# Merging edges within one chunk of 128, with the scatter-adds of a step one after the other

**Profiler page.** The page is one execution under the profiler, slowest core; times in us unless marked ns, Lnnn a source line. Parts: engine busy times, 40 slices in busy tenths (PEclk is TensorE's granted clock), DMA queues, the critical chain, the costliest instruction groups (busy, mean ns, idle before and its releaser), DMA issues.

```text
span 1328.0 us, 25866 instructions
## 1 busy us (share of the span) xinstructions
PE 1277.4 (96%) x7662; PEld 1125.6 (85%) x7662; DVE 1157.4 (87%) x2538; ACT 979.6 (74%) x1703; POOL 507.9 (38%) x528
## 2 busy tenths in 40 slices
PE   6999999999999999999999999999899899999991
PEld 5888888888888888888888888888888788888881
DVE  4888888888889999999999999999778688888882
ACT  5887878787887887888788788788666456566661
POOL 0000000000000565665555565555231667767754
PEclk9999999999999999999999999999999899999996
DMA  9467776677653777877778768766433344344421
GB/s 290 166 245 239 277 253 244 245 253 276 242 196 141 226 205 218 244 200 230 228 202 238 217 204 249 209 193 177 164 119 109 101 119 142 126 144 130 144 80 47
DMA packets 94157, 256.70 MB, mean 193 GB/s; under 512 B 17054, under 2 KB 31128, under 8 KB 81732
## 3 DMA queue, kind: packets, MB, share of 16 engines
q1 hardware_dynamic: 63288, 207.28, 44.7%
q0 software_dynamic: 30816, 48.78, 16.7%
HBM read 116.43 MB, written 142.03 MB: 195 GB/s over the span
## 4 chain that ended last, share of the span: by engine, by line
PE 89%; DMA 4%; issue 2%; DVE 1%; ACT 1%; POOL 1%; SPq 0%; POOLq 0%; DVEq 0%
PE z L874 53%; PE z L915 24%; PE xT L842 9%; PE xT L929 3%; DMA xin<-in_x_dram 2%; DMA out_dram<-y 2%; POOL out_dram L533 1%; DMA out_dram<-y,out_at 1%; DVE h_lo L645 1%; ACT h_hi L563 0%; ACT z L565 0%; DVE y L809 0%; ACT x_hi L555 0%; POOL aggr L510 0%; DMA aggr<-aggr_table,aggr_from 0%
## 5 line engine op out<-in xcount | busy, mean ns | idle before, releaser
L563 ACT ACTIVATE h_hi<-z,bias 128x512 fp32r<-128x512 f32 (+1 forms) x492 | 339.1, 689 | 202.6 <-PE z L874 195.6
L565 ACT ACTIVATE z<-z,bias 128x512 f32<-128x512 f32 (+1 forms) x492 | 324.2, 659 | 0.0
L645 DVE TENSOR_TENSOR h_lo<-z,h_hi 128x1024 fp32r<-128x1024 f32 (+1 forms) x246 | 296.8, 1207 | 6.1 <-ACT z L565 6.1
L637 DVE TENSOR_TENSOR x_lo<-xT,x_hi 128x1024 fp32r<-128x1024 f32 (+1 forms) x122 | 148.3, 1216 | 80.2 <-ACT x_hi L555 78.5
L495 POOL DMA_INDIRECT aggr_table<-sums,add_at x98 | 167.3, 1707 | 114.5 <-DMA aggr_table<-sums,add_at 72.9
L915 PE MATMUL z<-hi_w,h_hi 128*128 128x256 f32 (+1 forms) x980 | 199.2, 284 | 2.1 <-DVE y L809 2.1
L915 PE MATMUL z<-hi_w,h_lo 128*128 128x256 f32 (+1 forms) x980 | 197.0, 282 | 0.0
L915 PE MATMUL z<-lo_w,h_hi 128*128 128x256 f32 (+1 forms) x980 | 196.9, 282 | 0.0
L617 ACT ACTIVATE y<-y,minus_mean,rstd 128x256 f32<-128x256 f32 (+1 forms) x344 | 182.9, 595 | 1.1 <-DVE minus_mean L760 1.1
L814 DVE BATCH_NORM_STATS2 stats<-y 128x6 f32<-128x256 f32 (+1 forms) x490 | 172.2, 414 | 6.1
L915 PEld LDWEIGHTS z<-hi_w,h_hi 128*128 128x128 f32 (+1 forms) x980 | 159.6, 190 | 12.2 <-issue 2.2
(11 more groups left out here) (82 smaller groups left out, 2047.6 us busy)
## 6 DMA issues: line engine op xcount, KB each, us to landing
aggr_table<-zeros SPq DMA_DIRECT2D x40, 1280.0 KB, 9.4
out_dram<-y SPq DMA_DIRECT2D x48, 1024.0 KB, 4.0
xin<-in_x_dram SPq DMA_DIRECT2D x47, 1024.0 KB
dst_add<-in_dst_dram SPq DMA_DIRECT2D x48, 256.0 KB, 4.4
e_in<-in_edge_attr_dram SPq DMA_DIRECT2D x24, 512.0 KB, 5.2
x_edge<-xg SPq DMA_DIRECT2D x24, 512.0 KB, 6.0
xin<-x_edge SPq DMA_DIRECT2D x24, 512.0 KB, 5.0
xg<-in_x_dram,x_from POOLq DMA_INDIRECT x98
```

What stands on the lines that cost most here:

```text
L563: nc.scalar.activation(hi[:, step.slot(2), m, 0:N], z[:, m, 0:N], ACT.Relu, bias=bias[:, m:m + 1]).then_inc(high_done, 1)
L565: nc.scalar.activation(z[:, m, 0:N], z[:, m, 0:N], ACT.Relu, bias=bias[:, m:m + 1]).then_inc(relu_done, 1)
L637: nc.vector.tensor_tensor(lo[:, :, 0:N], xT[:, :, 0:N], hi[:, :, 0:N].bitcast(FP32), ALU.subtract).then_inc(x_split, 1)
L645: nc.vector.tensor_tensor(lo[:, step.slot(2), :, 0:N], kept[:, :, 0:N], hi[:, step.slot(2), :, 0:N].bitcast(FP32), ALU.subtract).then_inc( ...
```

**Starting point.**

| what | value |
|---|---|
| time, median of 3 runs | 1328.5 us (1328.07 to 1333.0) |
| profiled execution, its own time | 1329.77 us |
| its span in the profile | 1328.0 us |
| granted TensorE clock, mean | 0.986 of full speed |
| PE / DVE / ACT / POOL busy | 96% / 87% / 74% / 38% |
| chain that ended last | PE 89%, DMA 4%, issue 2% |
| scatter-adds (L495), 98 of them | 167.3 us of POOL busy, first at 432.4, last at 919.6 us |
| row gathers to `xg` (L483), 98 of them | median 1042 ns each |
| copies of a list of rows `x_from` (L466), 25 of them | 764 ns each |

**Computes.**

```python
aggr = segment_sum(edge_attr_256, dst, num_segments=50000)   # scatter-add of 12500 rows
h = relu(concatenate([x, aggr], -1) @ W1 + b1)               # (50000, 512) @ (512, 256)
h = relu(h @ W2 + b2)                                        # 256 x 256
out = layernorm(x + h @ W3 + b3, axis=-1)
```

**Patch.** Duplicates are merged within one chunk only: `same` has one mask of 128x128 per chunk, the second sum takes two matmuls where it took four, and so two adds of a pair can hit the same row of the table. GpSimd therefore waits before each scatter-add until all earlier ones have landed, and issues each of the pair's two row gathers right behind one add, where both stood ahead of the adds. In the edge steps the mask that tells which rows are written out now counts, for each of chunks 1 to 3, all chunks before it (three comparisons of 128, 256 and 384 elements, where there were two of 256).

```diff
--- before.py
+++ after.py
@@ -165,7 +165,7 @@
         eps = sb("eps", [LANES, 1])
         zeros = sb("zeros", [LANES, ZERO_SUB * D])
         identity = sb("identity", [LANES, LANES])
-        upto = sb("upto", [LANES, 2, LANES])
+        upto = sb("upto", [LANES, LANES])
         spare = sb("spare", [LANES, SUB])
         spare_i = sb("spare_i", [LANES, SUB], INT32)
 
@@ -198,9 +198,9 @@
         e_in = sb("e_in", [LANES, 2, SUB, D])
         e_hi = sb("e_hi", [LANES, 2, 2, D], FP32R)
         e_lo = sb("e_lo", [LANES, 2, 2, D], FP32R)
-        same = sb("same", [LANES, 2, 3, LANES], FP32R)
+        same = sb("same", [LANES, 2, 2, LANES], FP32R)
         sums = sb("sums", [LANES, 2, 2, D])
-        above = sb("above", [LANES, 2, 2, LANES], BF16)
+        above = sb("above", [LANES, 3, 3, LANES], BF16)
         n_upto = sb("n_upto", [LANES, 2, 2])
         to_spare_all = sb("to_spare_all", [LANES, CHUNKS])
         below = sb("below", [LANES, CHUNKS])
@@ -441,14 +441,13 @@
                            pattern=[[0, SUB // 2], [LANES, 2]], base=nodes, channel_multiplier=1
                            ).then_inc(constants, 1)
             nc.gpsimd.memset(identity[:, :], 0.0).then_inc(masks_cleared, 1)
-            nc.gpsimd.memset(upto[:, 0, :], 1.0).then_inc(masks_cleared, 1)
-            nc.gpsimd.memset(upto[:, 1, :], 0.0).then_inc(masks_cleared, 1)
-            pool.wait_ge(masks_cleared, 3)
+            nc.gpsimd.memset(upto[:, :], 0.0).then_inc(masks_cleared, 1)
+            pool.wait_ge(masks_cleared, 2)
 
             nc.gpsimd.affine_select(out=identity[:, :], in_=identity[:, :], compare_op=ALU.not_equal,
                                     fill=1.0, base=0, pattern=[[-1, LANES]], channel_multiplier=1
                                     ).then_inc(constants, 1)
-            nc.gpsimd.affine_select(out=upto[:, 1, :], in_=upto[:, 1, :], compare_op=ALU.is_ge,
+            nc.gpsimd.affine_select(out=upto[:, :], in_=upto[:, :], compare_op=ALU.is_ge,
                                     fill=1.0, base=-1, pattern=[[1, LANES]], channel_multiplier=-1
                                     ).then_inc(constants, 1)
             pool.wait_ge(biases_loaded, 48)
@@ -478,25 +477,23 @@
                     if j0 == 0:
                         reached(pool, x_kept[half], pair.turns(4, 16))
                         list_rows(x_from, x_from_set, dst_i, group * SUB, half, P, J, group + 1)
-                    apart()
-                    for j in (j0, j0 + 1):
-                        nc.gpsimd.indirect_dma_start(
-                            out=xg[0:P, half, j, :], out_offset=None, in_=x[:, :],
-                            in_offset=bass.IndirectOffsetOnAxis(ap=x_from[0:P, half, j:j + 1],
-                                                                axis=0)
-                        ).then_inc(x_fetched[half], 16)
                     reached(pool, own_known, pair.count(plus=1))
                     list_rows(add_at, add_at_set, own_i, group * SUB + j0, pair.slot(2), P, 2,
                               pair.count(plus=1))
-                    reached(pool, added, pair.count(32))
                     reached(pool, sums_copied, pair.count(plus=1))
-                    apart()
                     for j in range(2):
+                        reached(pool, added, pair.count(32, 16 * j))
+                        apart()
                         nc.gpsimd.indirect_dma_start(
                             out=table[:, :], in_=sums[0:P, pair.slot(2), j, :], in_offset=None,
                             out_offset=bass.IndirectOffsetOnAxis(
                                 ap=add_at[0:P, pair.slot(2), j:j + 1], axis=0),
                             compute_op=ALU.add).then_inc(added, 16)
+                        nc.gpsimd.indirect_dma_start(
+                            out=xg[0:P, half, j0 + j, :], out_offset=None, in_=x[:, :],
+                            in_offset=bass.IndirectOffsetOnAxis(
+                                ap=x_from[0:P, half, j0 + j:j0 + j + 1], axis=0)
+                        ).then_inc(x_fetched[half], 16)
 
                 if is_edge_step(s + 2):
                     f = s + 2 - FIRST_EDGE
@@ -654,10 +651,10 @@
 
                 for j in range(2):
                     nc.vector.scalar_tensor_tensor(
-                        out=same[0:P, pair.slot(2), j:2 * j + 1, 0:P],
-                        in0=dst_rows_of(dst_add[:, gc % 2, :], slice(j0, j0 + j + 1), P, J),
+                        out=same[0:P, pair.slot(2), j, 0:P],
+                        in0=dst_rows_of(dst_add[:, gc % 2, :], j0 + j, P, J),
                         scalar=dst_f[0:P, bass.ds(group * SUB + j0 + j, 1)],
-                        in1=upto[0:P, 1 - j:2, 0:P], op0=ALU.is_equal, op1=ALU.mult,
+                        in1=upto[0:P, 0:P], op0=ALU.is_equal, op1=ALU.mult,
                         accum_out=n_upto[0:P, pair.slot(2), j:j + 1]).then_inc(same_done, 1)
 
             def own_shift_of(pair, group, P, j0):
@@ -680,15 +677,15 @@
                     out=to_spare[0:P, 0:J], in0=own_i[0:P, bass.ds(group.count(SUB), J)],
                     scalar=-1.0, in1=spare[0:P, 0:J], op0=ALU.mult, op1=ALU.add
                 ).then_inc(out_spare_done, 1)
-                for j in range(2, J):
+                for j in range(1, J):
                     nc.vector.tensor_scalar(
-                        above[0:P, j - 2, :, 0:P],
-                        dst_rows_of(dst_add[:, group.slot(2), :], slice(0, 2), P, J),
+                        above[0:P, j - 1, 0:j, 0:P],
+                        dst_rows_of(dst_add[:, group.slot(2), :], slice(0, j), P, J),
                         dst_f[0:P, bass.ds(group.count(SUB, j), 1)], None, ALU.is_equal, ALU.add,
                         accum_out=n_above[0:P, j:j + 1]).then_inc(n_above_done, 1)
 
             def mark_out_shift(group, P, J):
-                reached(dve, n_above_done, group.count(2, J - 2))
+                reached(dve, n_above_done, group.count(SUB - 1, J - 1))
                 reached(dve, out_spare_done, group.count(plus=1))
                 nc.vector.scalar_tensor_tensor(
                     out=shift[0:P, 0:J], in0=n_above[0:P, 0:J], scalar=1.0,
@@ -922,9 +919,9 @@
                     reached(pe, same_done, pair.count(2, 2))
                     reached(pe, e_split, pair.count(plus=1))
                     reached(pe, x_split, s.count(plus=2))
-                    for j, blocks in enumerate((((0, 0), (1, 1)), ((2, 1),))):
-                        passes = [(same[0:P, pair.slot(2), block, 0:P], e[0:P, pair.slot(2), of, :])
-                                  for block, of in blocks for e in (e_hi, e_lo)]
+                    for j in range(2):
+                        passes = [(same[0:P, pair.slot(2), j, 0:P], e[0:P, pair.slot(2), j, :])
+                                  for e in (e_hi, e_lo)]
                         for n, (mask, e) in enumerate(passes):
                             last = nc.tensor.matmul(xT[0:P, 0, j * D:(j + 1) * D], mask, e,
                                                     start=n == 0, stop=n == len(passes) - 1)
```

**Estimate beforehand.** GpSimd's two landings in a row per pair were to bound the pairs' stage: 11 to 12.2 us a step against 10.0, 1.5 us times 48 steps, about 72 us. Expected was 1400 us, range 1345 to 1445 us.

**Effect.** The kernel now needs 10.2% more time.

The changed kernel takes 1467.78 us (median of 4 executions, 1457.61 to 1471.38), the kernel before beside it 1329.29 us. The ratio is 1.1021 with a 95% interval of 1.0995 to 1.1047: slower by 10%, 138.5 us.

The account below looks back on a forecast made before the run.

Parts of the forecast that it names:

- TensorE sets the pace, two matmuls less are worth 0.24 us a step: Pairs' stage: TensorE, busy for all of 390 us, loses two matmuls of 0.12 us; 10.0 us a step becomes about 9.76.
- The prediction's 12 us: Pairs' stage: what the two matmuls taken from TensorE would save over 49 pairs.
- That gain is worth nothing, because GpSimd's chain of two landings becomes the longer one: Pairs' stage: two landings in a row per pair make 11 to 12.2 us a step, so freed TensorE time is worthless.
- ScalarE may run only two pairs ahead, so all engines fall to GpSimd's pace: Pairs' stage: ScalarE's limit of two pairs ahead of the adds makes the stage fall to 11 to 12.2 us a step.
- The length of the chain, 11 to 12.2 us, then +1.5 us a step and 72 us: GpSimd's adds in the pairs' stage: 11 to 12.2 us a step against 10.0; 1.5 us times 48 steps, about 72 us.
- two quick turns of 4.7 us and two slow ones of 7.4 us: GpSimd's adds over two steps: landings of 3.8 us (quiet) and 6.5 us (bulk traffic) plus the turn, 24 us together.
- its discount, from 24 to 22 us: GpSimd's turns over two steps: about 22 us instead of 24 if the longer step thins the traffic.
- The bound of 12.2 us: Pairs' stage: upper end of the forecast step of 11 to 12.2 us, against 10.0 before.
- a list copy of 1 us: GpSimd's row-list copies, now following the second gather: can add 1 us where x_from is listed.
- A rival: Pairs' stage: gather behind second add stalls SyncE into a burst; gathers in front give about 10.5 us steps, 1340 to 1380 us.

**Why the prediction had the direction right and the size wrong.**

The main cause of the loss is the second scatter-add's wait for the first: put alone into the kernel before, it made it slower by 111.5 us (1441.9 against 1330.4 us) of the 138.5 us that the whole change costs. Under the whole change the waiting costs time in the steps only where adds land late beside bulk transfers: with every wait kept and four bulk transfers cut to an eighth (a part of the output is left out by this), the kernel took 1330.2 us, TensorE was busy for all of 390 us again, and a step took 9.82 us, as with the narrow masks and no wait between the adds.

- **TensorE sets the pace, two matmuls less are worth 0.24 us a step.** Right, and shown: with the narrow masks alone the step went from 10.06 to 9.82 us and the time fell by 0.6%, 8.5 us. The prediction's 12 us was the gain of this stage (11.5 us); 4.5 us of the span were lost again behind it, where VectorE's comparisons of the edge steps are wider. Of these 3.5 us lie in the edge steps, 385.3 against 381.8 us; under the serial adds with the gathers in front, too, the narrow masks' kernel had the longer ones, 381.7 against 378.7 us. So they go with this part of the change, but which instruction costs them wasn't tried.
- **That gain is worth nothing, because GpSimd's chain of two landings becomes the longer one.** Right. TensorE was busy for 325.5 of 390 us instead of all of them, and the chain of waits from 800 to 830 us is a row of landings with ScalarE's copy between.
- **ScalarE may run only two pairs ahead, so all engines fall to GpSimd's pace.** Right: it stood 198.6 us before its copies, in 44 of 49 pairs, where it had stood 8.9 us in 5 pairs.
- **The length of the chain, 11 to 12.2 us, then +1.5 us a step and 72 us.** This is the step that failed: the term for the chain of landings was too small. Measured was 12.54 against 10.06 us, +2.48 us a step, 118.9 us over 48 steps. The prediction counted two quick turns of 4.7 us and two slow ones of 7.4 us, a turn being the time from one add to the next, 24 us in two steps or 12.0 us a step; measured were 4.65 and 4.69 us, 7.23 and 8.53 us, 25.1 us together. About half of what the 72 us lack was its discount, from 24 to 22 us, on the ground that a longer step thins the traffic; the other half is the slow turn of 8.53 us. The mean DMA share did fall, from 0.75 to 0.61, but not beside the first adds. ScalarE makes the rows for the store right behind its stalled copy (copy at 802.10, store at 804.40 us), and SyncE stalls on a late gather. So the 1 MB store started 1.5 us after one first add and 2.25 MB within 2.4 us of the next, and these adds landed after 6.4 and 7.7 us. That the count of two slow and two quick came out is partly luck: both slow adds were expected in one pair, and with the gathers behind the adds they are the first ones of both pairs. The bound of 12.2 us is also too low for its own terms: 24 us and a list copy of 1 us in every second step make 12.5. That this lies near the 12.54 measured is luck too, as the copy took 0.20 us and lay under a landing.
- **The place of the gathers was charged as a list copy of 1 us.** Its effect is seen on SyncE instead. The gather behind the second add made the store of `x_edge` wait (234.3 us in all, 1.5 before), and four transfers went out in one burst. With the gathers back in front, and the wait kept, the time was 1445.4 instead of 1467.8 us, so their place costs 22.4 us on top of the wait, and 0.34% without it (1332.8 us). A rival had it that their place makes nearly the whole loss; that is refuted, as a step still took 12.25 us.
- **Left out: the end of the stage.** From the last copy of sums to the first list for the edge steps it took 48.2 instead of 32.4 us, +15.8 us. Of this, 10.3 us lie ahead of the last pair's first add: it started 13.0 us after ScalarE's copy, 2.7 before, as both adds of the pair ahead still had to land one by one. The other 5.5 us lie in the last pair itself, which has 106 rows in each add. Before, its adds landed after 9.4 and 26.5 us side by side; after, one landed after 24.4 us and only then the other was issued, to land after 9.6 us. Another 5.2 us lie in the edge steps, by one profiled execution of each kernel: from the first list to the end the kernel before took 381.8 us, with the gathers alone behind the adds 387.2, with the narrow masks alone 385.3 and with the wait alone 378.7. These differences add up to 5.8 us. How the place of the gathers costs 5.4 us there stays open.

The steps make 118.9 of the 138.5 us and the end of the stage and the edge steps 21.0; by the first alone the time would have been 1448 us.

The Trainium skill bears on both halves of the cause. In "DMA: Bandwidth & Descriptors", section "Rules for kernel authors", it says of accumulating DMAs beside another access of the same bytes: "Wait for the earlier DMA's semaphore". So once two adds may meet in one row, the wait is the price of correctness; no run here left it out. In the same page, section "Queues, rings and completion order", it says that each DMA engine takes turns between the queues that have work. That agrees with landings of 3.8 us with little traffic beside them and 6.4 to 7.7 us beside bulk transfers, though no run here tells turns in the engines from contention in the memory.

What the runs don't settle: how much of the 111.5 us of the lone wait would go with less traffic, since traffic was cut only under the whole change, and the masks' share under the serial adds (1445.4 us with, 1441.9 us without them, intervals that overlap).

**What to carry to other kernels.**

A wait put between two DMAs that were in flight together puts their landings in a row, and it is priced from the slow landings, not from the median: over 500 to 900 us the adds' median landing even fell, from 5.9 to 4.0 us, while the kernel became 10% slower. Add up the whole loop from landing to landing, compare it with the step of the busiest engine (9.5 us fit into 9.8, 12.5 don't), and take no discount for thinner traffic before it is clear what releases that traffic: here a loop that stalled on a landing released its loads and stores on top of the next landing. A transfer on an in-order issuing engine that waits for late work also delays all behind it, so look at who waits for whatever is moved.

```profile
DMA to landing us min/median/max: 3.7/5.9/9.3
```

```profile
DMA to landing us min/median/max: 3.7/4.0/9.7
```

The first line is of the kernel before, the second of the changed one, for all adds from 500 to 900 us.

**What the hardware showed beside it.**

TensorE's granted clock halved after an idle stretch. In the kernel with serial adds and the gathers in front, three stretches of 4 us (busy us of PE, PEld, DVE, ACT and POOL, then granted clock, DMA share, GB/s) show no matmul at all, then a clock of 0.50, that is 1.2 GHz where 1.00 is 2.4 GHz, and then its way back:

```profile
700.00:704.00 4.00, 0.00 (x0) 0.00 (x0) 2.37 (x8) 0.60 (x2) 2.09 (x3) 0.80 0.77 237
704.00:708.00 4.00, 3.96 (x14) 3.48 (x15) 0.00 (x0) 4.00 (x8) 1.62 (x1) 0.50 0.30 33
708.00:712.00 4.00, 4.00 (x24) 3.54 (x23) 3.23 (x9) 3.67 (x7) 2.62 (x2) 0.84 0.24 25
```

From 505 to 895 us the mean there was 0.93, and 0.97 in the changed kernel. The chain of waits from 700 to 755 us of that kernel holds landings, GpSimd's work and ScalarE's copy but nothing of TensorE, so the slow stretch lies beside it.

In the two kernels a scatter-add of 106 rows landed after 9.4 to 26.5 us, one of 128 rows after 3.7 to 9.7 us from 500 to 900 us. The Trainium skill, in "DMA: Bandwidth & Descriptors", section "Why a DMA increments its semaphore by 16 and not by 1", says that a transfer is spread over the largest number of engines up to 16 that divides the outer sizes of both its sides. By an estimate from this rule that is 16 engines for 128 rows and 2 for 106. The two times agree with it in their order; no run here varies the number of rows alone.
